# Self-attention scores of a decoder layer: 32-row tiles instead of 64-row tiles on TensorE

**Profile.** The page is one execution under the profiler, slowest core; times in us unless marked ns, Lnnn a source line. Parts: engine busy times, 40 slices in busy tenths (PEclk is TensorE's granted clock), DMA queues, the critical chain, the costliest instruction groups (busy, mean ns, idle before and its releaser), DMA issues.

```text
span 918.7 us, 25433 instructions
## 1 busy us (share of the span) xinstructions
PE 860.9 (94%) x7413; PEld 715.2 (78%) x7414; DVE 531.0 (58%) x1596; ACT 456.9 (50%) x1317; POOL 348.2 (38%) x495
## 2 busy tenths in 40 slices
PE   3799999999999999999999999974999999999993
PEld 2477778777877787778777877753899999999993
DVE  3567777877887787778777877744122222222221
ACT  1446555655565555555555555531354454454451
POOL 2333433443344334433443344321234434334431
PEclk9999999999999999999999999985999999999998
DMA  5223333343333333422222224331211111111110
GB/s 150 84 73 90 92 97 81 88 93 94 81 88 96 91 81 88 101 63 58 66 67 52 58 66 95 139 136 28 87 52 49 54 53 53 53 47 47 52 53 9
DMA packets 37915, 69.13 MB, mean 75 GB/s; under 512 B 11442, under 2 KB 23201, under 8 KB 37506
## 3 DMA queue, kind: packets, MB, share of 16 engines
q1 hardware_dynamic: 31826, 55.93, 23.0%
q0 software_dynamic: 6064, 12.89, 4.7%
HBM read 57.25 MB, written 12.46 MB: 76 GB/s over the span
## 4 chain that ended last, share of the span: by engine, by line
PE 91%; DVE 3%; issue 2%; ACT 1%; DMA 1%; POOL 1%; ACTq 0%; SPq 0%; DVEq 0%; POOLq 0%
PE pair L719 14%; PE bank L729 13%; PE bank L577 9%; PE bank L409 7%; PE bank L453 6%; PE pair L513 6%; PE pair L530 5%; PE bank L418 4%; PE bank L590 3%; PE pair L519 3%; PE bank L560 3%; PE pair L534 3%; PE bank L460 3%; PE bank L466 3%; PE pair L482 2%
## 5 line engine op out<-in xcount | busy, mean ns | idle before, releaser
L762 ACT ACTIVATE arena<-bank 128x224 f32<-128x224 f32 (+2 forms) x323 | 122.5, 390 | 142.8 <-PE bank L453 46.9
L719 PEld LDWEIGHTS pair<-arena 128*128 128x128 f32 x1120 | 130.4, 192 | 3.5 <-ACT arena L762 1.8
L719 PE MATMUL pair<-arena 128*128 128x128 f32 x1120 | 130.9, 276 | 1.3 <-ACT arena L762 1.3
L729 PE MATMUL bank<-mem,arena 128*128 x560 | 126.8, 380 | 1.5 <-ACT arena L941 1.5
L729 PEld LDWEIGHTS bank<-mem,arena 128*128 128x128 f32 x560 | 103.8, 190 | 14.4 <-issue 1.9
L941 ACT ACTIVATE arena<-pair,arena 128x128 f32<-128x128 f32 x280 | 76.0, 382 | 59.6 <-PE bank L729 57.9
L1318 POOL TENSOR_SCALAR arena<-arena 112x1 f32<-112x1 f32 x96 | 19.9, 207 | 221.0 <-DVE arena L970 218.4
L409 PE MATMUL bank<-ident,arena 112*128 112x112 f32 (+2 forms) x546 | 86.1, 272 | 14.5 <-DVE arena L974 10.8
L836 ACT ACTIVATE probx<-pair,arena 125x448 f32<-125x448 f32 x96 | 57.3, 631 | 74.3 <-PE pair L534 74.3
L1257 DVE COPY arena<-mem 128x1024 f32 x35 | 24.3, 694 | 114.4 <-PE pair L719 113.4
L823 ACT ACTIVATE mem<-pair 112x896 f32<-112x896 f32 x64 | 58.6, 917 | 55.3 <-PE pair L519 55.3
(11 more groups left out here) (141 smaller groups left out, 1514.8 us busy)
## 6 DMA issues: line engine op xcount, KB each, us to landing
arena<-in_ctx SPq DMA_DIRECT2D x32, 375.0 KB
ctxT<-in_ctxT SPq DMA_DIRECT2D x32, 375.0 KB, 3.1
mem<-in_w SPq DMA_DIRECT2D x20, 512.0 KB, 8.1
mem<-in_w SPq DMA_DIRECT2D x2, 3072.0 KB, 14.0
mem<-in_x SPq DMA_DIRECT2D x32, 112.0 KB, 7.3
x_rows<-arena SPq DMA_DIRECT2D x32, 112.0 KB, 1.9
x_rows<-mem SPq DMA_DIRECT2D x32, 112.0 KB, 1.9
arena<-in_b SPq DMA_DIRECT2D x1, 1024.0 KB, 5.4
```

Source lines behind the costliest of these rows:

```text
L719: mm = pe.matmul(hT_ps[odd][:, k, :], w1_now[:, c, P * k:P * k + P], xsT[:, c, :], start=(c == 0), stop=(c == KC - 1))
L729: mm = pe.matmul(y_ps, hidT[:, k, :], w2[:, e, FC + k, :], start=(k == 0), stop=(k == FC - 1))
L762: return act.activation(dst, src, ACT.Copy)
```

**Timings so far.**

| | before |
|---|---|
| time, median of 3 | 921.11 us (920.72 to 921.13) |
| time of the profiled execution | 920.49 us |
| its span, first to last instruction | 918.7 us |
| mean granted TensorE clock, of 1 | 0.975 |
| PE busy | 860.9 us (94%) |
| PEld busy | 715.2 us (78%) |
| DVE busy | 531.0 us (58%) |
| ACT busy | 456.9 us (50%) |
| POOL busy | 348.2 us (38%) |
| PE in the chain that ended last | 91% |

**Reference program.**

```python
def _L0_attn_ref(x, Wq, Wk, Wv):
    q = (x @ Wq.T).reshape(N, S, H, hd).transpose(0, 2, 1, 3)      # H = 16, hd = 16, S = 112
    k = (x @ Wk.T).reshape(N, S, H, hd).transpose(0, 2, 1, 3)
    v = (x @ Wv.T).reshape(N, S, H, hd).transpose(0, 2, 1, 3)
    energy = jnp.einsum('nhqd,nhkd->nhqk', q, k)
    attn = jax.nn.softmax(energy / jnp.sqrt(jnp.float32(hd)), axis=3)
    out = jnp.einsum('nhql,nhld->nhqd', attn, v)
    return out.transpose(0, 2, 1, 3).reshape(N, S, D)
...
x = x + _L0_attn_ref(_layernorm(x, axis=-1), L0_attn_Wq, L0_attn_Wk, L0_attn_Wv)
```

**Patch.** Each query chunk is expanded into two blocks instead of four, each of which keeps one head's 16 rows in every 32. A tile of the scores then has 32 rows and two heads, and the four tiles of a chunk go to four PSUM banks: tile r writes bank r % 2 of pair V[r // 2], chunk 0 the left half of it and chunk 1 the right. A float32 score matmul streams 224 columns instead of 448, and there are eight of them per sequence instead of four. The bfloat16 pass for the maximum keeps its 16 matmuls of 112 columns, now with 32 rows, each call over the two banks of one pair and over both chunks; its first call waits for both expansions instead of one. The order of heads in the probabilities changes, and the multiplication with the values picks them in the new order.

```diff
--- before.py
+++ after.py
@@ -36,6 +36,8 @@
 EARLY = 5 * WE
 SELF = 6144
 HQ = 4
+HT = 2
+RT = HT * HD
 HV = 32
 VG = H // HQ
 R = GD + 1
@@ -56,7 +58,7 @@
     p = np.arange(P)
     f = lambda a: np.ascontiguousarray(a, dtype=np.float32)
     misc = np.zeros((P, 8 + 8 + 28 + 8 + 36 + 36 + T), np.float32)
-    misc[:, 0:HQ] = p[:, None] % (HQ * HD) // HD == np.arange(HQ)[None]
+    misc[:, 0:HT] = p[:, None] % RT // HD == np.arange(HT)[None]
     misc[:, 8:16] = np.arange(E)[None] - E
     misc[:, 16:44] = P * np.arange(28)[None]
     misc[:, 44:52] = REGION * np.arange(E)[None]
@@ -94,7 +96,7 @@
         x_over = (E * WE - EARLY - SELF) // D
         ident = sb("ident", [P, P])
         misc = sb("misc", [P, 124 + T])
-        head_of = misc[:, 0:HQ]
+        head_of = misc[:, 0:HT]
         token = sb("token", [P, B + 1], I32)
         b1 = sb("b1", [P, E, FC])
         small = sb("small", [P, 64])
@@ -193,7 +195,7 @@
             assert taken[0] <= EARLY + SELF
             return v
 
-        qexp = [over(P, HQ * T).rearrange("p (h t) -> p h t", h=HQ) for _ in range(KC)]
+        qexp = [over(P, HT * T).rearrange("p (h t) -> p h t", h=HT) for _ in range(KC)]
         prob = over(T, H * T).rearrange("p (h t) -> p h t", h=H)
         neg_diag = over(T, H * T // 2).bitcast(BF16).rearrange("p (h t) -> p h t", h=H)
         wqk, wv = (over(P, KC * n).rearrange("p (c n) -> p c n", c=KC) for n in (2 * D, D))
@@ -473,14 +475,16 @@
             def self_max(b, c):
 
                 pe.wait_ge(Z["act_kT"], b + 1)
-                pe.wait_ge(Z["dve_qexp"], KC * b + c + 1)
+                pe.wait_ge(Z["dve_qexp"], KC * (b + 1))
                 if not isinstance(b, int) or b > 1:
                     pe.wait_ge(Z["act_xexp"], KT * (b - 2) + 2 + c)
-                for i in range(HQ):
-                    for n in range(2):
-                        rows = slice(HQ * HD * n, HQ * HD * (n + 1))
-                        mm = pe.matmul(V[c][0:T, n, i * T:(i + 1) * T], top(qexp[c][rows, i, :]),
-                                       top(kT[rows, c, :]), start=True, stop=True)
+                for o in range(KC):
+                    for i in range(HT):
+                        for n in range(2):
+                            rows = slice(RT * (2 * c + n), RT * (2 * c + n + 1))
+                            at = T * (HT * o + i)
+                            mm = pe.matmul(V[c][0:T, n, at:at + T], top(qexp[o][rows, i, :]),
+                                           top(kT[rows, o, :]), start=True, stop=True)
                 mm.then_inc(Z["pe_smax"], 1)
 
             def q_turn(b):
@@ -507,10 +511,11 @@
             def self_scores(b):
 
                 pe.wait_ge(Z["dve_smax"], KC * (b + 1))
-                for c in range(KC):
-                    for n in range(2):
-                        rows = slice(HQ * HD * n, HQ * HD * (n + 1))
-                        pe.matmul(V[c][0:T, n, 0:HQ * T], kT[rows, c, :], qexp[c][rows, :, :], start=True, stop=False)
+                for o in range(KC):
+                    for r in range(P // RT):
+                        rows = slice(RT * r, RT * r + RT)
+                        pe.matmul(V[r // 2][0:T, r % 2, HT * T * o:HT * T * (o + 1)], kT[rows, o, :],
+                                  qexp[o][rows, :, :], start=(o == 0), stop=False)
 
             def self_shift(b, c):
 
@@ -555,9 +560,11 @@
                 if not isinstance(b, int) or b > 1:
                     pe.wait_ge(Z["dve_x2"], b - 1)
                 pe.wait_ge(Z["act_sexp"], KC * b + c + 1)
-                for h in range(HC * c, HC * c + HC):
-                    at = HV * (h % HQ)
-                    mm = pe.matmul(pvT_ps[at:at + HV, h // HQ, :], v1[:, h, :], prob[:, h, :], start=True, stop=True)
+                for o in range(KC):
+                    for q in range(HQ):
+                        h = HC * o + HQ * c + q
+                        mm = pe.matmul(pvT_ps[HV * q:HV * q + HV, h // HQ, :], v1[:, h, :],
+                                       prob[:, HC * c + HQ * (q // HT) + HT * o + q % HT, :], start=True, stop=True)
                 if c == KC - 1:
                     mm.then_inc(Z["pe_pv"], 1)
 
@@ -1004,8 +1011,8 @@
 
                 dve.wait_ge(Z["act_kT"], b + 1)
                 dve.wait_ge(Z["pe_sexp"], KC * b)
-                dve.tensor_tensor(qexp[c], qk_ps[:, c, :].unsqueeze(1).to_broadcast([P, HQ, T]),
-                                  head_of.unsqueeze(2).to_broadcast([P, HQ, T]), ALU.mult)\
+                dve.tensor_tensor(qexp[c], qk_ps[:, c, :].unsqueeze(1).to_broadcast([P, HT, T]),
+                                  head_of.unsqueeze(2).to_broadcast([P, HT, T]), ALU.mult)\
                    .then_inc(Z["dve_qexp"], 1)
 
             def q_rope(b):
```

**After the run.** New time over old: 0.9768, so faster.

The changed kernel takes 899.72 us (median of 4 runs, 898.28 to 901.73) against 920.91 us before (4 runs, 920.55 to 921.13): 21.2 us less, ratio 0.9768 with a 95% interval of 0.9750 to 0.9785. The profiled execution of the changed kernel took 901.73 us, the longest of its four; its span is 900.0 us.

A forecast was written before the change was run, and what follows sets the result against it. TensorE was taken to bound the pipeline of sequences; 0.74 us in each of 32 sequences gives 23.7 us, less about 2 us for waits: 921.1 - 21.7 = 899.4. Predicted 899 us, between 894 and 915.

The forecast's parts named there:

- small term: Waits that the shorter period uncovers elsewhere in the kernel: about 2 us taken off the expected saving.
- bound the pipeline of sequences: TensorE, busy 18.27 of each 18.30 us period: what its score matmuls give back comes off the time.
- The changed group: Float32 scores on TensorE: 0.95 us instead of 1.69, priced from the cross scores, saving 0.74 us per sequence.
- four row tiles overlap as four column tiles do: Float32 scores: four row tiles run side by side, inferred from four value-product matmuls starting within 0.1 us.
- The strongest way to the other side: Float32 scores: no overlap of four tiles, 3.0 us, 963 us; only in twos, near 921. Slower 0.07, the same 0.06.
- VectorE's halved expansion: VectorE's two expansions, 1.16 us before, halve their elements; this was claimed to lie off the path.
- The bfloat16 pass: TensorE's bfloat16 pass keeps its number of matmuls, columns and pairing; no saving was counted for it.
- GpSimd's diagonals: Two diagonals end at 313.13 us, the shortened scores at about 313.86, so the first shift still finds its diagonal.

**Why the prediction was right, and where its small term went.**

The forecast was 899 us and 899.72 were measured. The main cause is that the float32 scores run on four row tiles side by side where there were two, so that each row tile streams half as many columns: the group fell from 1.69 to 0.96 us on an engine that is busy for the whole period, and the period of one sequence from 18.30 to 17.57 us. 32 sequences times 0.73 us are 23.4 us; measured were 21.2.

Point by point:

- TensorE was said to bound the pipeline of sequences, so that its saving comes off the time one for one. In the steady part, from the third period on, it does: the group gives 0.73 us and the period gives 0.73 us. PE idles 0.04 us in a window of one period, where it idled 0.03 us before. In the first period it does not, as the last point shows.
- The changed group was priced at 0.95 us, from the untouched cross scores, whose eight instructions of 224 columns run in two row tiles. It takes 0.96 us. The price carried over because both groups put four instructions of 224 columns on each row tile. With the float32 scores of two of the four row tiles left out of the changed kernel, eight instructions took 0.95 us and the kernel 899.59 us.
- That four row tiles overlap as four column tiles do was marked as an inference. It held. The changed kernel's matmuls start in fours, the four within 20 ns, at 0, 280, 469 and 658 ns; in the kernel before, its eight started in twos at 0, 466, 842 and 1219 ns. The same sixteen narrow instructions on two row tiles of 64 rows took 1.70 us and the kernel 922.40 us, ratio 1.0006 (0.9995 to 1.0017) to the kernel before, so the number of row tiles is the cause and not the width of an instruction. The Trainium skill, page TensorEngine Tiling (Array Packing), section Tiling Modes, says that different tiles can load weights and multiply in parallel; the traces agree, with 0.96 us for four tiles and 0.95 us for two of them.
- The strongest way to the other side was that the four tiles run one after another (963 us) or in twos (no change). Neither occurred, not even where the program order asked for it: with all matmuls of one tile in front of those of the next the kernel took 899.35 us. The price of this rival was too low by its own working: half of 1.69 / 4 is 0.21 us and not 0.19, which gives 3.4 us for sixteen instructions and an estimate of 975 us. The 0.19 us is the later pace between two steps (469 - 280 ns), without the longer first step.
- VectorE's halved expansion was said to lie off the path. It fell from 1.16 to 0.69 us; with its former size put back, and 1.16 us again, the kernel took 899.94 us, ratio 0.9767 (0.9750 to 0.9784) to the kernel before, where the changed kernel has 0.9768.
- The bfloat16 pass was said to stay as it was. Its two groups took 0.36 and 0.34 us to the next group in the kernel before and 0.35 and 0.34 us in the changed one.
- GpSimd's diagonals were said to be ready for the earlier shift. They end 0.67 us before it.
- About 2 us were taken off for waits that the shorter period would uncover elsewhere. The size came out (23.4 - 21.2 = 2.2), but no row stood behind it, and what the traces show is only in part such waits: that the forecast meets the time within 1 us is partly luck. The steady part has none. One lies in the first period, before the pipeline has filled, and the rest of what is missing between the two profiled executions is mostly granted clock.

The first period of the kernel before, from the first float32 score group (L513):

```profile
19.82 3.33 PE L513 MATMUL pair<-mem,arena 64*112 64x448 f32 x8 [1.92 <-DVE arena L1033]
23.08 0.96 PE L519 MATMUL pair<-mem,ones 112*112 112x448 bf16 x4
...
25.59 0.38 PE L409 MATMUL bank<-ident,arena 128*16 128x128 f32 x2 [0.49 <-DVE small L1199]
...
26.65 0.97 PE L560 MATMUL bank<-mem,arena 112*32 112x112 f32 x32 [0.57 <-DVE arena L1203]
27.56 2.04 PE L453 MATMUL bank<-arena,mem 128*128 128x112 f32 x16
```

And of the changed kernel:

```profile
19.96 1.85 PE L517 MATMUL pair<-mem,arena 32*112 32x224 f32 x16 [2.03 <-DVE arena L1040]
21.75 1.74 PE L524 MATMUL pair<-mem,ones 112*112 112x448 bf16 x4
...
25.74 0.38 PE L411 MATMUL bank<-ident,arena 128*16 128x128 f32 x2 [1.19 <-DVE small L1206]
...
26.80 1.72 PE L566 MATMUL bank<-mem,arena 112*32 112x112 f32 x32 [0.58 <-DVE arena L1210]
```

The score group gave back 1.47 us here (3.26 to 1.79), the shift behind it took 0.73 us more (0.80 to 1.53), and the wait for VectorE grew from 0.49 to 1.19 us. So the group that waited starts 5.77 us after the scores in the kernel before and 5.78 us in the changed one: nothing is left of the gain. The first two score groups are 16.88 us apart in the kernel before and 16.86 to 16.87 us in four variants of the changed kernel.

In the profiled execution of the changed kernel, the longest of the four, they are 18.45 us apart. The value product that starts at 26.80 us takes 1.65 us to the next group, where it took 0.91 us before, and the group behind it 2.70 us, where it took 1.87: that is the 1.57 us by which this execution's first period is longer than before. The windows of PE's first periods show the clock beside it (the granted clock is the third number from the end of a row). First the kernel before:

```profile
20.00:30.00 10.00, 8.94 (x75) 5.71 (x76) 3.72 (x19) 3.15 (x7) 3.48 (x7) 1.00 0.19 69
30.00:40.00 10.00, 5.79 (x40) 3.07 (x38) 7.56 (x16) 3.39 (x14) 4.81 (x6) 0.83 0.51 152
40.00:50.00 10.00, 9.07 (x94) 7.07 (x94) 3.88 (x10) 4.15 (x8) 1.89 (x4) 1.00 0.01 4
```

Then the changed kernel:

```profile
20.00:30.00 10.00, 8.24 (x68) 6.02 (x69) 3.73 (x19) 2.80 (x5) 3.63 (x8) 0.84 0.20 72
30.00:40.00 10.00, 5.79 (x61) 4.78 (x60) 6.87 (x16) 3.76 (x15) 3.26 (x4) 0.84 0.48 140
40.00:50.00 10.00, 9.58 (x83) 6.73 (x80) 3.66 (x9) 3.75 (x7) 3.45 (x6) 0.81 0.05 18
```

Both kernels spend part of their first periods at the level of 1.2 GHz, and this execution of the changed kernel more of it. The 1.00 of the first row needs care: the first score group of the kernel before took 3.26 us to the next group, and in the steady part 1.69 us at a granted clock of 1.00, so it ran at half pace although the row shows nothing of it. The first score group of the changed kernel did so too (1.79 us against 0.96).

The experts behind the 32 sequences, which the change does not touch, took 270.0 us from their first matmul to the end of the span in the profiled execution of the kernel before and 271.7 us in that of the changed kernel, at a granted clock of 1.00 and 0.86 in their first 11.4 and 11.8 us. The two spans differ by 18.7 us, 4.7 less than 23.4: some 0.7 us are the gain that the first period lost to the wait, 1.6 us the low clock there and 1.7 us the experts, and about 0.7 us stay without a cause shown. Neither low stretch needs the change: the kernel before with the narrow instructions also had its first two score groups 17.61 us apart, at a clock of 0.70 between 20 and 30 us, and 271.7 us for the experts. How often it falls to either kernel is open. The comparisons themselves differ by as much: the kernel before took 920.91 us in the first and 922.41 us in a later one, where two variants with the TensorE work of the changed kernel took 899.85 and 899.94 us, 22.5 us less and nearer to the full sum.

**What to carry to other kernels.**

Matmuls that contract over few rows are priced by the row tile with the most columns to stream, not by the number of instructions or of columns in all: here 0.95 and 0.96 us for four instructions of 224 columns on each of two or four tiles, and 1.70 us for eight on each of two. Where a block-expanded operand is mostly zeros, narrower tiles with fewer blocks leave the result as it is and halve the columns of each tile, and the price can be read beforehand from another group in the trace with as many instructions of the same width on one tile. It comes off the time where the engine is busy for the whole period, as here 17.54 of 17.58 us. It does not where the engine waits for another one in any case, as in the first period here, so such periods are left out when the saving is multiplied.

**What the runs showed of the hardware.**

The order of issue did not matter. With the four row tiles interleaved, in twos, and one tile after another, the group took 0.96, 0.97 and 0.98 us. The first matmuls of the four tiles started 6 or 7 ns apart for each place in program order (20, 34 and 40 ns from first to last), and all three kernels then started the next fours at 280, 469 and 658 ns. So a matmul seems to wait for the earlier ones of its own row tile and not for those of the others.

The Trainium skill, page TensorE: Matmul & The Clock Gate, part 3 (Packing small matmuls), says that matmuls keep program order in their starts and ends. Here the trace does not agree. In that order the first four records of the one-tile-after-another kernel are all of tile 0, and would have followed each other 189 ns or more apart; four starts were measured within 40 ns, and the group took 0.98 us.

The four row tiles write four PSUM banks here. The Trainium skill, page TensorEngine Tiling (Array Packing), section Restrictions and Gotchas, says that row tiles cannot use one bank at the same time; no run here put two of them on one bank, so that was not tried.
